# Gathering the expert tiles by token: an inverse slot table in place of a scatter of rows, and twelve steps of six tiles in place of a lead and eight steps of nine

## The chip, the cores and the metric

One NeuronCore of a Trainium2 chip runs the whole layer in one launch. The metric is the device time of that launch in microseconds. The engines are TensorE (PE in the profile, with PEld for its weight loads), VectorE (DVE), ScalarE (ACT), GpSimd (POOL) and SyncE (SP, which here only issues DMAs). Each runs its own list of instructions in order, and semaphores tie the lists together.

## The reference, cut to what matters

The input x is 16 batches of 256 tokens of width 128, all float32. It is layer-normed to xn, and the output is the sum of three parts.

```
xn  = layernorm(x)
out = x + attention_block(xn) + experts(xn)

attention_block(v): h = layernorm(v)*g1+b1; q,k,v_ = h@Wq+bq, h@Wk+bk, h@Wv+bv   # 16 heads of 8, 4 kv heads
                    rope(q,k); softmax over a causal window of 32; v1 = v + (attn@Wo+bo)
                    return v1 + gelu((layernorm(v1)*g2+b2)@Wf1+bf1)@Wf2+bf2        # 128 -> 512 -> 128
experts(v):         scores = v@gate.T (8 experts); the two best, each with its weight from a softmax
                    that keeps only scores within 2% ; for both: w2[e] @ (silu(w1[e]@v) * (w3[e]@v))
```

So each of 4096 tokens goes to two of eight experts (8192 token-expert pairs), and 128 pairs of one expert make a tile. The kernel allots 72 tiles (9216 slots), so that every expert's last tile may be partly empty.

## The kernel before, in words

**Start.** x is loaded, normed and transposed in eight groups of four 128-token tiles; one product for each tile gives q, k, v and the expert scores. DVE then works out the routing in a chain of small operations on tables of 32x8: the best and second-best expert of each token, its rank inside the expert (two PE products with a triangle and with ones), and from these the slot of each pair (`slotf`, line 630; `slot`, line 632). Further DVE work follows: the distances of the scores for the weights (lines 634 to 642), the bias and the rotation of batches 0 and 1 (`add_bias`, `rotate`), the expert of each of the 72 tiles (lines 663 to 667), and the weights (lines 670 to 673).

**Rows to slots.** A DRAM buffer `xs` of 9216 rows of 130 floats is first filled with blank rows (SP, line 343). POOL then sends every row of xn to its two slots: 64 indirect DMAs of 128 rows (`scatter`, line 444). A row carries two numbers behind its 128 values, twice its token number and its second slot, from which the number of the pair can be told later. The rest of a group's rows must be out before `add_bo` adds a bias to them in place.

**Lead.** While POOL does this, seven steps (`LEAD`) do attention only, one batch each.

**Tile steps.** Eight steps follow (`MSTEPS`), each with nine expert tiles (`TILES`) and one batch of attention (batches 7 to 14). A tile on PE is a transposition of its 128 rows (`transpose_xs`), seven 128x128 products for w1 and w3 (`up_products`), and four for w2 (`down_product`); every float32 product is two instructions. ACT does the silu and takes the result out of PSUM (`take_y`); DVE copies the transposed rows (`take_xsT`) and multiplies the two halves (`gated`). `gated` also works out the number of each row's pair (line 759), after waiting for `y_stored`: the store of the tile three before. POOL stores each tile's result by those numbers into `ys` with an indirect DMA (`scatter_y`, line 454). SP loads the next rows (65 KB) and weights (448 KB) into one of three buffers.

**What sets the order.** The five lists are written out by hand: each engine's `step(k, p, m)` puts the parts of batch k, k-1, k-2 and k-3 between the parts of the tiles of step m. Two of the tile steps' pairs run as a loop. In a step PE starts `up_products` of the next tile when `gated` has released the PSUM banks of the last; `down_product` of a tile stands one tile behind, and waits for the copy of the transposed rows two tiles ahead. In the steps from batch 8 on, POOL does the bias and rotation of the batch two ahead, the step of the values (`value_steps`) and, from batch 6, the masked half of the weights (`newer_part`, line 292); in the lead DVE does all of these but `value_steps`.

**Tail.** After the tiles come batch 15 and three steps that finish batches 13 to 15, the dense feed-forward of eight groups of 512 tokens (`up`, line 1190; `gelu`; `down`, line 1201), and the sum: POOL's `resid`, DVE's `add_experts` (line 777, the pairs' rows loaded back from `ys`) and `finish`, then SP's store of the group.

Of the kernel before, what the change touches and what calls it, by code (L numbers as in the profile page):

```python
# [43 lines left out]
LEAD = 7  # L44
TILES = 9
EARLY = LEAD + 1
MSTEPS = B - 1 - LEAD
# [5 lines left out]
assert GROUPS_A == 1 + LEAD  # L53
QKV = (NH + 2 * NKV) * HD
VW = NKV * HD + NKV
XW = D + 2
NO_PAIR = 1e6
NEG = -1e30


def layer(nc, x, wqkv, bqkv, wo, bo, g1, b1, g2, b2, wf1, bf1, wf2, bf2, gate, w13, w2,
          ident, cosf, sinf, older, newer, qmask, vmask, tri, rev, tilegrid, slotgrid, xs, ys, out):
# [4 lines left out]
    with ctx:  # L67
# [8 lines left out]
        xn_sb = sb("xn_sb", [P, NT, XW])  # L76
# [25 lines left out]
        blank_sb = sb("blank_sb", [P, 8, XW])  # L102
        slotgrid_sb = sb("slotgrid_sb", [P, SLOT_TILES])
# [16 lines left out]
        def table(*shape):  # L120
# [19 lines left out]
        slotf = sb("slotf", [P, NT, 2])  # L140
        slot = sb("slot", [P, NT, 2], I32)
# [31 lines left out]
        xsb = sb("xsb", [P, 3, XW])  # L173
        pair = sb("pair", [P, 3], I32)
# [8 lines left out]
        qkv_sb = gT_sb.rearrange("p b c n -> p (b c n)")[:, 0:NT * (QKV + E)].rearrange("p (t c) -> p t c", c=QKV + E)  # L183
# [13 lines left out]
        zeros_set, pool_consts, consts_set = sem("zeros_set"), sem("pool_consts"), sem("consts_set")  # L197
        xs_zeroed = sem("xs_zeroed")
# [8 lines left out]
        dist_ready, slots_ready, experts_ready, mult_ready = (sem("dist_ready"), sem("slots_ready"),  # L207
                                                              sem("experts_ready"), sem("mult_ready"))
# [3 lines left out]
        rope_parts_dve, rope_ready_dve = sem("rope_parts_dve"), sem("rope_ready_dve")  # L212
        vt_ready, vbd_ready, own_psum, older_psum, own_kept = (sem("vt_ready"), sem("vbd_ready"),
                                                               sem("own_psum"), sem("older_psum"), sem("own_kept"))
        chosen, rowmax_ready, shifted, pO_ready, pO_ready_dve, dv_ready = (
            sem("chosen"), sem("rowmax_ready"), sem("shifted"), sem("pO_ready"), sem("pO_ready_dve"), sem("dv_ready"))
# [5 lines left out]
        scattered = [sem(f"scattered{i}") for i in range(GROUPS_A)]  # L222
# [6 lines left out]
        pair_ready, y_waited, pairs_in = sem("pair_ready"), sem("y_waited"), [sem(f"pairs_in{i}") for i in range(4)]  # L229
# [3 lines left out]
        N_SMALL = 18  # L233
# [4 lines left out]
                                                    "y_ready", "bo_added"))}  # L238
# [34 lines left out]
        def early(b):  # L273
            return isinstance(b, int) and b < EARLY

        def rope_count(b):

            return (rope_ready_dve, b + 1) if early(b) else (rope_ready, b + 1 - EARLY)

        def in_lead(b):  # L280
            return isinstance(b, int) and b < LEAD - 1

        def part_count(b):

            return (pO_ready_dve, b + 1) if in_lead(b) else (pO_ready, b + 2 - LEAD)

        def newer_part(ops, eng, b):
            ready = pO_ready_dve if in_lead(b) else pO_ready
            eng.wait_ge(pT_ready, 2 * b + 2)
            if some(b):  # L290
                eng.wait_ge(pv_psum, b)
            ops.tensor_tensor(pO.rearrange("p n g q -> p (n g) q"), pT.rearrange("p n g q -> p (n g) q"),  # L292
                              bc(newer_sb.rearrange("p (a q) -> p a q", a=1), [P, NBLK * G, WIN]), ALU.mult).then_inc(ready, 1)

        def add_bias(ops, eng, b):
            eng.wait_ge(qkv_scaled, b + 1)
            if some(b):
                eng.wait_ge(heads_psum, b)
# [26 lines left out]
        def _(sp):  # L325
# [15 lines left out]
            for r0 in range(0, SLOT_TILES, 8):  # L341
                n = min(8, SLOT_TILES - r0) * XW
                sp.dma_start(xz[:, r0 * XW:r0 * XW + n], blank_sb.rearrange("p r d -> p (r d)")[:, 0:n]).then_inc(xs_zeroed, 16)
# [23 lines left out]
            for p in range(3):  # L367
                load_slots(0, p)
# [1023 lines left out]
```

## Time and profile before

| | us |
|---|---|
| median of 3 runs (565.1 to 574.54) | 567.14 |
| profiled execution, its time | 567.99 |
| profiled execution, its span | 566.1 |
| mean granted clock of TensorE, share of full speed | 0.891 |

| engine | busy us | share of the span |
|---|---|---|
| PE | 453.2 | 80% |
| DVE | 365.5 | 65% |
| POOL | 297.5 | 53% |
| ACT | 236.6 | 42% |

The span runs from the first to the last instruction; 1.9 us of the execution lie outside it. The span's four stages are told apart by their first PE instructions in the trace: the start, up to the first scores; the lead; the tile steps from the first product with expert weights; the tail from the first product of the dense feed-forward. A busy share is a mean over all of them.

### The profile page before, as it was taken

What the parts mean: (1) busy time and instruction counts of PE and PEld (TensorE: products, weight loads), DVE (VectorE), ACT (ScalarE), POOL (GpSimd) and SP (SyncE); (2) the same over time, 40 slices, a digit from 0 to 9 for tenths busy, and PEclk for the clock granted to TensorE, in tenths of its full rate; (3) what the DMA queues carried; (4) which work ended last, traced back from release to release, by engine and by line L of the source; (5) the groups of instructions that cost most, each with busy time, mean ns of one, the idle gap of its engine ahead of it and who ended that gap; (6) DMA issues with size and microseconds to landing.
All of it is one profiled execution on the core that took longest, in us unless ns stands there. A gap on an engine that the chain in (4) does not pass through costs nothing.

```text
span 566.1 us, 11471 instructions
## 1 busy us (share of the span) xinstructions
PE 453.2 (80%) x3246; PEld 414.6 (73%) x3247; DVE 365.5 (65%) x979; ACT 236.6 (42%) x519; POOL 297.5 (53%) x401
## 2 busy tenths in 40 slices
PE   3912237987878988998889889888989899997977
PEld 2802236977867987897779889888989797673757
DVE  7778158887875747667576477575675664145785
ACT  2682215233441544545534534445345355553210
POOL 4617727676771645736555457357464545704530
PEclk9965669577776999999998999989999899988979
DMA  7951401010111444544444444434535440402132
GB/s 214 343 203 44 133 34 39 28 35 33 39 33 39 146 150 129 163 133 147 139 127 130 137 145 151 141 124 132 162 130 166 126 164 3 149 1 82 31 111 76
DMA packets 40716, 63.87 MB, mean 113 GB/s; under 512 B 6990, under 2 KB 27218, under 8 KB 40544
## 3 DMA queue, kind: packets, MB, share of 16 engines
q1 hardware_dynamic: 35456, 54.65, 31.0%
q0 software_dynamic: 4352, 8.47, 4.5%
q8 instruction: 24, 0.39, 0.3%
q10 hardware_dynamic: 864, 0.20, 0.2%
q14 instruction: 20, 0.16, 0.1%
HBM read 47.95 MB, written 15.87 MB: 113 GB/s over the span
## 4 chain that ended last, share of the span: by engine, by line
PE 51%; DVE 20%; issue 12%; POOL 5%; DMA 4%; another core or an unknown queue 3%; ACT 3%; DVEq 0%; POOLq 0%; ACTq 0%
PE bank L1163 15%; PE bank L1176 7%; PE bank L1127 5%; PE bank L1201 5%; DMA scratch_ys<-ysb,pair 4%; PE bank L1190 4%; PE bank L1126 4%; PE bank L1104 3%; PE bank L1091 2%; DVE inter L767 2%; PE bank L1137 2%; DVE pT L704 2%; DVE x_sb L777 2%; DVE xn_sb L560 1%
## 5 line engine op out<-in xcount | busy, mean ns | idle before, releaser
L1163 PE MATMUL bank<-xsT,w_sb 128*128 128x128 f32 x1008 | 133.0, 286 | 28.9 <-DVE inter L767 27.4
L1163 PEld LDWEIGHTS bank<-xsT,w_sb 128*128 128x128 f32 x1008 | 122.7, 198 | 35.7 <-issue 33.1
L454 POOL DMA_INDIRECT scratch_ys<-ysb,pair x72 | 75.2, 1044 | 30.8 <-issue 21.4
L444 POOL DMA_INDIRECT scratch_xs<-xn_sb,slot x64 | 66.5, 1038 | 31.3 <-issue 17.7
L1176 PE MATMUL bank<-w_sb,inter 128*128 x576 | 79.9, 282 | 2.4 <-DVE xsT L751 1.0
L751 DVE COPY xsT<-bank 128x128 f32<-128x128 f32 x72 | 20.9, 290 | 89.4 <-PE bank L1152 89.4
L1176 PEld LDWEIGHTS bank<-w_sb,inter 128*128 128x128 f32 x576 | 70.0, 192 | 4.5 <-issue 3.8
L249 POOL TENSOR_TENSOR spare_sb<-eps_sb 128x1 f32<-128x1 f32 x87 | 17.8, 204 | 101.4 <-ACT ysb L959 98.7
L959 ACT ACTIVATE ysb<-bank 128x128 f32<-128x128 f32 x72 | 19.9, 276 | 111.6 <-PE bank L1176 111.4
L1127 PE MATMUL bank<-dv,pO 128*128 128x36 f32 x256 | 56.4, 307 | 3.7 <-ACT h2T_sb L917 3.7
L1104 PE MATMUL bank<-kT,qbd 128*128 128x128 f32 x224 | 36.7, 311 | 20.7 <-DVE S L690 19.8
L1127 PEld LDWEIGHTS bank<-dv,pO 128*128 128x128 f32 x256 | 46.6, 227 | 5.3 <-issue 5.3
L759 DVE SCALAR_TENSOR_TENSOR pair<-xsb,slotgrid_sb 128x1 int32<-128x1 f32 x72 | 43.8, 608 | 9.8 <-DMA scratch_ys<-ysb,pair 9.7
L1104 PEld LDWEIGHTS bank<-kT,qbd 128*128 128x128 f32 x224 | 32.4, 221 | 22.5 <-DVE S L690 20.9
L1126 PE MATMUL bank<-vbd,pT 128*128 128x36 f32 x224 | 47.6, 300 | 0.0
L1091 PE MATMUL bank<-kT,qbd 128*128 128x128 f32 x256 | 40.4, 308 | 4.6 <-issue 3.9
L940 ACT ACTIVATE S<-bank 128x512 f32<-128x512 f32 x32 | 19.2, 599 | 55.9 <-DVE pT L704 42.0
L1091 PEld LDWEIGHTS bank<-kT,qbd 128*128 128x128 f32 x256 | 36.7, 220 | 6.9 <-issue 6.0
L1126 PEld LDWEIGHTS bank<-vbd,pT 128*128 128x128 f32 x224 | 41.1, 228 | 0.7 <-issue 0.7
L767 DVE TENSOR_TENSOR inter<-bank,act 128x384 f32<-128x384 f32 x72 | 40.2, 558 | 1.0
L292 POOL TENSOR_TENSOR pO<-pT,newer_sb 128x1024 f32<-128x1024 f32 x10 | 23.6, 2362 | 31.5 <-DVE pT L704 31.3
L952 ACT ACTIVATE act<-bank 64x128 f32<-64x128 f32 x72 | 19.4, 270 | 48.6 <-PE bank L1163 36.9
(148 smaller groups left out, 855.2 us busy)
## 6 DMA issues: line engine op xcount, KB each, us to landing
w_sb<-in_w SPq DMA_DIRECT2D x72, 448.0 KB
scratch_xs<-blank_sb SPq DMA_DIRECT2D x9, 520.0 KB, 5.8
xsb<-scratch_xs SPq DMA_DIRECT2D x72, 65.0 KB
w_sb<-scratch_ys SPq DMA_DIRECT2D x8, 512.0 KB, 4.2
w_sb<-in_w SPq DMA_DIRECT2D x1, 2048.0 KB, 11.0
out_dram<-x_sb SPq DMA_DIRECT2D x8, 256.0 KB, 2.4
scratch_ys<-ysb,pair POOLq DMA_INDIRECT x72, 2.8
scratch_xs<-xn_sb,slot POOLq DMA_INDIRECT x64
```

Of the source, the lines that this page charges most:

```text
L292: ops.tensor_tensor(pO.rearrange("p n g q -> p (n g) q"), pT.rearrange("p n g q -> p (n g) q"), bc(newer_sb.rearrange("p (a q) -> p a q", ...
L444: nc.gpsimd.indirect_dma_start(xs, bass.IndirectOffsetOnAxis(ap=slot[:, t, c:c + 1], axis=0), xn_sb[:, t, :], None).then_inc(scattered[g], 16)
L454: nc.gpsimd.indirect_dma_start(ys, bass.IndirectOffsetOnAxis(ap=pair[:, i % 3:i % 3 + 1], axis=0), ysb[:, i % 3, :], None, bounds_check=2 ...
L759: nc.vector.scalar_tensor_tensor(pair[:, b:b + 1], xsb[:, b, D + 1:XW], slotgrid_sb[:, ds(j, 1)], xsb[:, b, D:D + 1], ALU.is_equal, ALU.ad ...
L767: nc.vector.tensor_tensor(inter[:, p, 0:FULL], h3_bank[:, 0:FULL], act1[:, p, 0:FULL], ALU.mult).then_inc(inter_ready, 1)
L1091: last = nc.tensor.matmul(bank[0][:, i * GW:(i + 1) * GW], qbd[:, p, n].rearrange("p h q -> p (h q)"), kT[:, p, :, (n + 1) * WIN:(n + 2) * ...
L1104: last = nc.tensor.matmul(bank[1][:, i * GW:(i + 1) * GW], qbd[:, p, n].rearrange("p h q -> p (h q)"), kT[:, p, :, n * WIN:(n + 1) * WIN], ...
L1126: nc.tensor.matmul(to, pT[:, n].rearrange("p g q -> p (g q)"), vbd[:, p, n, :], start=True, stop=False)
L1127: last = nc.tensor.matmul(to, pO[:, n].rearrange("p g q -> p (g q)"), dv[:, p, n, :], start=(n == 0), stop=True)
L1163: last = nc.tensor.matmul(to[:, c % EC * P:(c % EC + 1) * P], w13_sb[:, i % 3, c * P:(c + 1) * P], xsT[:, p, :], start=True, stop=True)
L1176: last = nc.tensor.matmul(y_bank[:, 0:D], inter[:, p, c * P:(c + 1) * P], w2_sb[:, ds(at + c * P, P)], start=(c == 0), stop=(c == EC - 1))
L1201: last = nc.tensor.matmul(bank[6 + i % 2][:, t * D:(t + 1) * D], gT[i % 4][:, c, t * P:(t + 1) * P], wf2_sb[:, c, :], start=(c == 0), stop ...
```

## The change

- `LEAD` is gone. There are twelve tile steps of six tiles, each with one batch (0 to 11), and batches 12 to 15 stand in the tail. Seventy-two tiles as before.
- The scatter of rows, the blank rows, `xs`, and the two extra columns are gone. xn is stored once, in eight DMAs of 256 KB (SP), and each tile's 128 rows are gathered from it by token number with an indirect DMA on POOL (`gather_x`), three tiles ahead.
- The table of tokens by slot is made on chip. For chunks of 8 of the 64 columns of slots, DVE writes two one-hots, of the slot's place in its tile (128 wide) and of its tile (72 wide), multiplies the second by the pair's number plus one, and PE adds up 64 products of the two in one bank. From it DVE works out `token` and `pair` for all 72 tiles at once.
- So `gated` has neither the line on `pair` nor the wait for `y_stored` (ACT's `take_y` still has its own).
- `newer_part`, `value_steps`, `add_bias` and `rotate` are DVE's in all steps. POOL keeps the gathers, the stores of results, `rstd2_of`, `add_bo` and `resid`.
- The distances (8 linked DVE operations and a last one) and the weights' end move from the start to behind step 0 and step 1, and ACT's exponential of the distances with them.
- In the tail the parts of the feed-forward and of the sum are spread over the steps of batches 12 to 18 by tables.

```diff
-LEAD = 7
-TILES = 9
-MSTEPS = B - 1 - LEAD
+TILES = 6
+MSTEPS = 12
...
+UP_AT = {(MSTEPS, 0): (0, (0, 1)), (MSTEPS, 1): (0, (2, 3)), (MSTEPS, 2): (1, (0, 1)), (MSTEPS, 4): (1, (2, 3)),
+         (MSTEPS + 1, 0): (2, (0, 1)), (MSTEPS + 1, 3): (2, (2, 3)),
...
+DOWN_AT = {(MSTEPS, 3): 0, (MSTEPS, 5): 1, (MSTEPS + 1, 5): 2, (MSTEPS + 2, 3): 3, (MSTEPS + 2, 5): 4, (MSTEPS + 3, 5): 5,
+           (MSTEPS + 5, 0): 6, (MSTEPS + 6, 6): 7}
+EXPERTS_AT = {(MSTEPS + 3, 4): 0, (MSTEPS + 4, 1): 1, (MSTEPS + 4, 3): 2, (MSTEPS + 4, 5): 3, (MSTEPS + 5, 1): 4, (MSTEPS + 5, 3): 5,
+              (MSTEPS + 6, 4): 6, (MSTEPS + 6, 5): 7}
...
+            for g in range(GROUPS_A):
+                sp.wait_ge(xn_ready, g + 1)
+                sp.dma_start(xnv[:, 4 * g:4 * g + 4, :], xn_sb[:, 4 * g:4 * g + 4, :]).then_inc(xn_stored, 16)
...
+            def gather_x(j):
+                if j == 0:
+                    pool.wait_ge(tokens_ready, 1)
+                    pool.wait_ge(xn_stored, 16 * GROUPS_A)
+                if j >= 3:
+                    pool.wait_ge(xsT_psum, j - 2)
                 nc.gpsimd.indirect_dma_start(
+                    xsb[:, j % 3, :], None, xn, bass.IndirectOffsetOnAxis(ap=token[:, j:j + 1], axis=0)).then_inc(slots_in[j % 3], 16)
+
+            def scatter_y(j):
+                if j == 0:
+                    pool.wait_ge(pairs_known, 1)
+                pool.wait_ge(y_ready, j + 1)
+                nc.gpsimd.indirect_dma_start(ys, ... pair[:, j:j + 1] ...)
...
+            def step(k, m=None):
+                for i in range(TILES):
+                    if m is not None and within(TILES * m + i + 3):
+                        gather_x(TILES * m + i + 3)
+                    if m is not None and some(TILES * m + i):
+                        scatter_y(TILES * m + i - 1)
+                    if i == 0 and exists(k - 3):
+                        rstd2_of(k - 3)
+                    if i == 3 and exists(k - 1):
+                        add_bo(k - 1)
...
+            def place(c):
+                q, cols = c % 2, slice(8 * c, 8 * c + 8)
+                if c >= 2:
+                    dve.wait_ge(hot_used, c - 1)
+                nc.vector.tensor_tensor(hotlo[:, q], iota (128 wide), slotlo[:, cols], ALU.is_equal)
+                shape = [P, 8, SLOT_TILES]
+                link(nc.vector.tensor_tensor(hothi[:, q], iota (72 wide), slothi[:, cols], ALU.is_equal))
+                nc.vector.tensor_tensor(hothi[:, q], hothi[:, q], order_sb[:, cols], ALU.mult).then_inc(hot_ready, 1)
...
+            for c in range(CHUNKS):        # PE, CHUNKS = 8
+                pe.wait_ge(hot_ready, c + 1)
+                for i in range(8):
+                    last = nc.tensor.matmul(bank[5][:, 0:SLOT_TILES], hotlo[:, c % 2, i, :], hothi[:, c % 2, i, :], ...)
+                last.then_inc(hot_used, 1)
...
             def gated(m, i, p):
-                dve.wait_ge(slots_in[b], 16 * (TILES // 3 * m + i // 3 + 1))
-                if some(TILES // 3 * m + i // 3):
-                    dve.wait_ge(y_stored[b], 16 * (TILES // 3 * m + i // 3))
-                nc.vector.scalar_tensor_tensor(pair[:, b:b + 1], xsb[:, b, D + 1:XW], slotgrid_sb[:, ds(j, 1)],
-                                               xsb[:, b, D:D + 1], ALU.is_equal, ALU.add).then_inc(pair_ready, 1)
...
             def step(k, p, m=None):        # DVE, in order
+                tile(0); weights_T(k - 1, 0); weights_T(k - 1, 1); newer_part(k - 1)
+                tile(1); values(k, p); value_steps(k, p); values_T(k + 1); h2_of(k - 3)
+                tile(2); shift(k, 0)
+                tile(3); shift(k, 1)
+                tile(4); add_bias(k + 2); rotate(k + 2)
+                tile(5); residual(k - 2); norm(k - 1)
```

The DVE step, the second indirect DMA and the operands with broadcasts are written shorter here than in the file.

## Rows read from the trace of the kernel before

**Rows 1.** Windows: start:end, its us, engines' busy us (instructions), PEclk, DMA share, GB/s.
```profile
112.00:128.00 16.00, 13.49 (x80) 12.86 (x79) 14.02 (x33) 6.25 (x14) 12.23 (x14) 0.73 0.12 39
205.00:242.00 37.00, 33.11 (x280) 31.55 (x279) 24.42 (x60) 16.79 (x42) 21.08 (x31) 1.00 0.49 144
```

**Rows 2.** Timeline of PE, first instructions of stages: start us, us, instruction [idle before <-releaser].
```profile
54.78 2.04 PE L1091 MATMUL bank<-kT,qbd 128*128 128x128 f32 x8 [3.48 <-issue]
...
100.24 2.07 PE L1104 MATMUL bank<-kT,qbd 128*128 128x128 f32 x8 [2.57 <-DVE S L690]
...
174.89 1.44 PE L1163 MATMUL bank<-xsT,w_sb 128*128 128x128 f32 x5 [1.30 <-DVE xsT L751]
...
204.75 1.80 PE L1163 MATMUL bank<-xsT,w_sb 128*128 128x128 f32 x14 [1.55 <-DVE inter L767]
...
242.11 1.80 PE L1163 MATMUL bank<-xsT,w_sb 128*128 128x128 f32 x14 [0.85 <-DVE inter L767]
...
476.50 1.88 PE L1190 MATMUL bank<-h2T_sb,wf_sb 128*128 128x512 f32 x4
```

**Rows 3.** Chain that ended last: start us, us, what ended it.
```profile
63.85 11.55 another core or an unknown queue
...
207.92 0.97 PE bank L1176 x8
208.89 1.56 PE bank L1163 x14
210.45 0.11 PE bank L1152
...
236.81 3.85 DMA scratch_ys<-ysb,pair
...
485.52 3.57 PE bank L1201 x32
```

**Rows 4.** Timeline of DVE in the tile step.
```profile
218.08 2.80 DVE L759 SCALAR_TENSOR_TENSOR pair<-xsb,slotgrid_sb 128x1 int32<-128x1 f32 x1
```

**Rows 5.** Timeline of POOL in the same step.
```profile
218.47 2.36 POOL L292 TENSOR_TENSOR pO<-pT,newer_sb 128x1024 f32<-128x1024 f32 x1
...
231.21 0.89 POOL L300 TENSOR_TENSOR qkb<-gT_sb,bqkv_sb 128x320 f32<-128x320 f32 x1
...
235.78 0.72 POOL L318 TENSOR_TENSOR kr<-ra,rb 128x256 f32<-128x256 f32 x1
```

**Rows 6.** Groups by line: busy us, mean ns of one, idle us before, its releasers.
```profile
L454 POOL DMA_INDIRECT scratch_ys<-ysb,pair x72 | 75.2, 1044 | 30.8 <-issue 21.4 <-POOL spare_sb L249 8.7
L759 DVE SCALAR_TENSOR_TENSOR pair<-xsb,slotgrid_sb 128x1 int32<-128x1 f32 x72 | 43.8, 608 | 9.8 <-DMA scratch_ys<-ysb,pair 9.7
L767 DVE TENSOR_TENSOR inter<-bank,act 128x384 f32<-128x384 f32 x72 | 40.2, 558 | 1.0
L765 DVE TENSOR_TENSOR inter<-bank,act 64x128 f32<-64x128 f32 x72 | 21.2, 295 | 4.8 <-ACT act L953 1.8 <-issue 0.9
L751 DVE COPY xsT<-bank 128x128 f32<-128x128 f32 x72 | 20.9, 290 | 89.4 <-PE bank L1152 89.4
```

**Rows 7.** Lines 444 and 454 alone: min/median/max ns, first to last; landing us.
```profile
L444 POOL DMA_INDIRECT scratch_xs<-xn_sb,slot x64: 957/962/1840, 43.2 to 159.3; - x64
...
DMA to landing us min/median/max: 2.1/2.8/5.1
```

**Rows 8.** Timeline of DVE in the start and the lead's first step.
```profile
41.25 0.69 DVE L630 TENSOR_REDUCE slotf<-h2T_sb 128x64 f32<-128x512 f32 x1
...
47.00 0.48 DVE L300 TENSOR_TENSOR qkb<-gT_sb,bqkv_sb 128x320 f32<-128x320 f32 x1
...
49.22 0.42 DVE L318 TENSOR_TENSOR kr<-ra,rb 128x256 f32<-128x256 f32 x1
...
54.22 0.68 DVE L663 TENSOR_TENSOR pO<-grid_sb,cnt 128x504 f32<-128x504 f32 x1
...
84.48 1.23 DVE L292 TENSOR_TENSOR pO<-pT,newer_sb 128x1024 f32<-128x1024 f32 x1
```

More of the change, by code:

```diff
@@ L518, in resid @@
+            for j in range(3):
+                gather_x(j)
+            for m in range(MSTEPS):
+                step(m, m)
+            scatter_y(SLOT_TILES - 1)
             def resid(i):
@@ new lines, in pair_weights, with add_bias @@
+            def pair_weights():
+                dve.wait_ge(route_exp, 1)
+                link(nc.vector.tensor_tensor(tmp, dist, keep, ALU.mult))
+                for c in range(2):
+                    link(nc.vector.tensor_reduce(mult[:, :, c], tmp[:, c], AX.X, ALU.add))
+                nc.vector.reciprocal(mult, mult).then_inc(mult_ready, 1)
+            def add_bias(b):
+                dve.wait_ge(qkv_scaled, b + 1)
+                if some(b):
+                    dve.wait_ge(heads_psum, b)
+                rows = ds(b * TPB, TPB)
+                nc.vector.tensor_tensor(qkb, qkv_sb[:, rows, 0:160],
+                                        bc(bqkv_sb[:, 0:160].rearrange("p (a c) -> p a c", a=1), [P, TPB, 160]), ALU.add)
+                nc.vector.tensor_tensor(vb, bc(qkv_sb[:, rows, 160:QKV].rearrange("p t (a c) -> p t a c", a=1), [P, TPB, G, 32]),
+                                        bc(bqkv_sb[:, 160:QKV].rearrange("p (a b c) -> p a b c", a=1, b=1), [P, TPB, G, 32]),
+                                        ALU.add).then_inc(qkv_biased, 1)
@@ L790, in step, with tile, tail, at @@
             def step(k, p, m=None):
[L792 to L796 removed]
+                def tile(i):
+                    if m is not None and within(TILES * m + i + 1):
+                        take_xsT(m, i + 1, (i + 1) % 2)
                     if m is not None:
[L798 to L801 removed]
+                        gated(m, i, i % 2)
+                def tail(i):
+                    if (k, i) in FINISH_AT:
+                        finish(FINISH_AT[k, i])
+                    if (k, i) in EXPERTS_AT:
+                        add_experts(EXPERTS_AT[k, i])
+                def at(i):
+                    if isinstance(k, int):
+                        tail(i)
+                tile(0)
                 if exists(k - 1):
@@ L853, in _ @@
[L853 to L867 removed]
+            take_xsT(0, 0, 0)
@@ L870, in _ @@
+            step(0, 0, 0)
+            pair_distances()
+            step(1, 1, 1)
+            pair_weights()
+            step(2, 0, 2)
+            with dve.Fori(0, (MSTEPS - 4) // 2) as i:
+                step(2 * i + 3, 1, 2 * i + 3)
+                step(2 * i + 4, 0, 2 * i + 4)
+            step(MSTEPS - 1, 1, MSTEPS - 1)
+            dve.wait_ge(mult_ready, 1)
+            for k in range(MSTEPS, B + 3):
+                step(k, k % 2)
         @block.scalar
@@ L979, in products, with tail @@
                         take_y(m, i)
+                def tail(i):
+                    if isinstance(k, int) and (k, i) in UP_AT:
+                        gelu(*UP_AT[k, i])
                 gates(0)
@@ L1292, in _ @@
             pe.wait_ge(qbd_ready, 1)
-            for k in range(LEAD):
-                step(k, k % 2)
+            pe.wait_ge(pool_consts, 1)
             pe.wait_ge(experts_ready, 1)
```

522 lines of the change are left out of this document (202 added, 320 removed).

## The prediction, made before the changed kernel was run

> **What bounds the kernel now.** I read the windows first, then PE's timeline at the stage borders, then the chain of waits through one tile step, then the costliest groups. PE's first scores stand at 54.78, its first product with expert weights at 174.89, its first product of the dense feed-forward at 476.50 [rows 2]. So the span of 566.1 us is a start of 54.8, a lead of 120.1, tile steps of 301.6 and a tail of 89.6.
>
> In the lead PE runs at 0.73 of its clock while DVE is busy 14.02 of 16 us [rows 1]: seven steps of attention alone, bound by DVE's chain and PE's low clock. The chain has a hole of 11.55 us there that nothing in the profile explains, right after one of 4.90 [rows 3]; without these 16.5 a lead step takes (120.1 - 16.5) / 7 = 14.8 us.
>
> A tile step takes 242.11 - 204.75 = 37.36 us [rows 2]. PE is busy 33.11 of 37.00, DVE 24.42, POOL 21.08 [rows 1]: PE is the bound, with 3.9 us of idle time. Two things make that. DVE's one-column operation on `pair` (line 759) lasts 2.80 us at 218.08, until POOL's `newer_part` of 2.36 us, begun at 218.47, has ended [rows 4, 5]; its mean over 72 is 608 ns [rows 6]. And POOL's bias and rotation of a batch (231.21 to 236.50) hold up a store of results, which the chain then follows for 3.85 us because `gated` waits for it [rows 3, 5].
>
> **The tile step after.** On PE a tile is 1.56 + 0.11 + 0.97 = 2.64 us [rows 3]; nine are 23.8, so a batch of attention is 37.4 - 3.9 - 23.8 = 9.7. Six tiles and a batch: 15.8 + 9.7 = 25.5. DVE: 24.4, less nine operations on `pair` (5.5), less three tiles of copy and gates at 0.290 + 0.295 + 0.558 (3.4) [rows 6], plus `newer_part` at 1.23, bias and rotation at 2.64 (47.00 to 49.64) and `value_steps`, which DVE has never run, at the 0.42 of the like-sized line 318 [rows 8]: 19.8. It stays below PE, about 3.3 us per tile against 4.3. POOL: 21.08, less nine stores of 1.04, `newer_part` 2.36 and the rotation 5.3, leaves 4.0; twelve indirect DMAs at 1.04 and the 0.43 ahead of each (30.8 / 72) [rows 6] add 17.7, together 21.7. PE stays the bound, and both causes of its idle time go. I take 26.2 for a step: 25.5, and 0.7 for hand-overs. Half of that is ACT, where the queries and the second half of the scores now stand in one gap ahead of a silu. The ends are 25.5 (no idle time) and 28.5 (25.5 at the share of 33.11 / 37.00 of now, for DVE is fuller than it was).
>
> **New waits.** `gather_x` waits for a transposition of three tiles before; behind it on POOL stands the store of an earlier tile, and for that, three tiles on, ACT's `take_y`. An indirect DMA lands after 2.8 us, at most 5.1 [rows 7]; three tiles are 13 us, less a tile's wait in POOL's list and 1.5 of issue, so 7 are left. I cost it at nothing; if that cover went, each late microsecond of a gather would be PE's. SP loses 72 row loads and their waits; its first load of weights still waits for the table of experts.
>
> **The start.** The slots are there at 41.94 [rows 8]. Then: four small operations, 0.9 (at most 0.69 each); eight chunks, each a one-hot of 1024 columns at 1.23 and two operations of 576 at 0.68 x 576 / 504 = 0.78, so 2.79 and 22.3 in all; the table of experts, about 2; three small ones, 0.6. Tokens stand at 67.8. Behind them wait POOL's first gather, SP's weights (just before) and batch 0: 0.8 for pairs and constants, 7.8 from batch 0's bias to its first scores (47.00 to 54.78) [rows 2, 8], 0.8 for the first tile's transposition and copy. First expert product at 77.2. That holds if PE keeps up. It has 64 products: at its high clock 0.22 each (1.56 / 7) [rows 3], 14 in all; at the low one, which the lead shows for four products in 2.07 [rows 2], 0.52 each, 33 from 45.6 on, and the first product at 88.7. I take 80, nearer the DVE end: PE's list is full from the second chunk, and the clock was 1.00 wherever it was kept full in the tile steps [rows 1].
>
> The stores of xn (eight of 256 KB for nine blank ones of 520 KB) and the load of w2 behind them end well before 77: nothing. The distances (nine operations of some 0.43) and the weights' end (2) are no longer in the start; between steps 0, 1 and 2 they hold DVE, and ACT waits in front of a silu with them. PE loses some 5 of the 6.5. Steps 0 to 2 lack the later parts of earlier batches, some 5 back; 2 for the first step's low clock remain.
>
> **The tail** has three more batches (12 to 14). At the low end they cost PE's work alone, 3 x 9.7 = 29; at the high end a lead step each, 3 x 14.8 = 44. I take 32, near the low end, because the feed-forward (a `down` of 3.57 for each of eight groups [rows 3], an `up` like it) stands between their parts, and the sum of the experts is spread out too: 89.6 + 32 = 121.6.
>
> **Sum:** 80 + 2 + 12 x 26.2 + 121.6 = 518.0, against 566.1; 1.9 lie outside the span, so 519.9 against the profiled 567.99. That execution is 0.85 above the median of 567.14, so I forecast **519**. The start costs 25, the tail 32, the tile steps 15; the lead gives 120.
>
> **A rule that speaks against it.** The 64 indirect DMAs of the lead took 957 ns at least and 962 in the median [rows 7], beside a DVE that did the same `newer_part` and rotation and was busy 14.02 of 16 [rows 1]. So no DVE work of that kind held POOL's descriptors up. The Trainium skill (SBUF — State Buffer, "Who interferes with whom") says that a DVE instruction with two SBUF inputs and a GpSimd instruction that reads SBUF share an interface, and that the second fully blocks. Line 759 behind `newer_part` agrees with it; the lead's DMAs don't show it. The rival below prices it for DMAs.
>
> **Rivals.**
> - *POOL becomes the bound, slower.* Place: the twelve indirect DMAs of a step, behind DVE's long operations. If each waited 1.0 us, as line 759 waited out its 2.36, a DMA takes 2.47 with its gap, POOL's step 12 x 2.47 + 4.0 = 33.6, and the time is 519 + 12 x 7.4 = 608. It decides from (26.2 - 4.0) / 12 = 1.85 us per DMA on, and is slower by 2% from 2.26. Rows 7 speak against it; that no row has gathers and stores in one list speaks for it. 4%.
> - *DVE and the hand-overs become the bound.* DVE has 19.8 of 26.2 us in one in-order list that PE meets twice per tile. At 28.5 a step: 519 + 28 = 547. 18%.
> - *The start is dearer.* The products at the low clock (+9), or the hole of 16.5 again, since the first weights are loaded in the same way: 528 to 536, both 544. 12%.
> - *The lead is not removed but moved.* Attention steps in the tail at 14.8 (+12) on top of the 547: 559 to 570, no change. 6%.
> - *The forecast*, 504 to 533: 60%.
>
> **Range.** A measurement of this kernel can tell about 2%, 11.3 us, from no change: faster is under 555.8, slower over 578.5. Low end: start 77.2, steps at 25.5, tail with 29 less 5 for the gaps of now: some 501, of which I keep 504. The high end, 550, takes in the second and third rival. Faster 60 + 12 + 16 = 88%, same 8%, slower 4%.
>
> **What would show it.** First expert product near 80; step period near 26 with PE's busy share over 0.95, no DVE operation in the tile stretched beyond its median, POOL's DMAs at 1.0 us; the tail some 121 long. Wrong if a step is over 28 (then which engine releases `up_products`: DVE late by its own list, or a gather landing late), if PE's one-hot products end long after DVE's last chunk, or if PE's clock falls in the tail's steps.

## The result and the profile after

The changed kernel takes 522.09 us (median of 10 runs, 519.73 to 523.0) beside 570.92 for the kernel before in the same sessions (10 runs, 565.1 to 574.54): a ratio of 0.917, 95% interval 0.913 to 0.920. Ratios here and below compare fast executions with fast ones, since some run at a lower clock and take longer, so a ratio can differ by up to 0.005 from the quotient of the two medians. The forecast was 519, range 504 to 550, with 0.88 on faster. The profiled execution took 521.58 with a span of 519.8 and a mean granted clock of 0.921, where before it was 567.99, 566.1 and 0.891.

| part of the span | before | forecast | after |
|---|---|---|---|
| start, to the first attention scores (before) or the first expert product (after) | 54.8 | 80 | 83.2 |
| lead | 120.1 | 0 | 0 |
| tile steps, to the first dense product | 301.6 | 316.4 | 318.6 |
| tail | 89.6 | 121.6 | 118.0 |
| span | 566.1 | 518.0 | 519.8 |

First the windows of after (start:end, its us, busy us of PE, PE's weight loads, DVE, ACT and POOL with their instructions, granted clock, DMA share, GB/s): the one-hot products of the start, and one tile step of the loop.

```profile
45.66:73.24 27.58, 27.58 (x128) 27.38 (x128) 20.00 (x25) 0.00 (x0) 0.00 (x0) 0.50 0.02 6
...
215.22:241.01 25.79, 24.72 (x213) 23.96 (x213) 19.86 (x51) 14.11 (x32) 14.74 (x16) 1.00 0.43 136
```

The second row answers to the second of [rows 1]. PE was busy 33.11 of 37.00 us and is now busy 24.72 of 25.79: its idle time fell from 3.9 to 1.1 us a step. The first row is the surprise: for 27.58 us PE had no gap at all, and the granted clock was 0.50 from end to end.

The costliest groups of after (line, engine, operation, tiles, count, busy us, mean ns, idle us before and what ended it):

```profile
L1136 PE MATMUL bank<-xsT,w_sb 128*128 128x128 f32 x1008 | 133.6, 286 | 13.5 <-DVE inter L741 11.0
...
L401 POOL DMA_INDIRECT scratch_ys<-ysb,pair x72 | 77.4, 1074 | 126.6 <-ACT ysb L925 117.5
L394 POOL DMA_INDIRECT xsb<-scratch_xn,token x72 | 73.5, 1021 | 70.7 <-DVE token L572 45.1
...
L739 DVE TENSOR_TENSOR inter<-bank,act 64x128 f32<-64x128 f32 x72 | 21.2, 295 | 38.0 <-ACT act L919 32.9
```

The 144 indirect DMAs take 1.02 and 1.07 us, as the stores of before did [rows 6], and POOL waits for ACT's results in front of its stores, 117.5 us in all: it is the one that waits. DVE waits for ACT's silu (line 919) ahead of its gates.

The ends of PE's timeline of after (start us, us, instruction, idle before and its releaser): the start and the tail.

```profile
45.66 27.58 PE L1038 MATMUL bank<-hothi,hotlo 128*128 128x72 f32 x128 [8.92 <-DVE hothi L553]
77.38 0.47 PE L1051 MATMUL bank<-ident_sb,qr 128*128 128x128 f32 x1 [4.13 <-DVE kr L629]
...
82.24 0.45 PE L1125 MATMUL bank<-ident_sb,xsb 128*128 128x128 f32 x1 [3.32 <-ACT qbd L894]
83.17 3.19 PE L1136 MATMUL bank<-xsT,w_sb 128*128 128x128 f32 x14 [0.48 <-DVE xsT L730]
...
401.77 1.88 PE L1163 MATMUL bank<-h2T_sb,wf_sb 128*128 128x512 f32 x4
...
481.63 0.41 PE L1087 MATMUL bank<-ident_sb,h 128*128 128x128 f32 x2 [3.81 <-issue]
...
504.77 0.69 PE L1087 MATMUL bank<-ident_sb,h 128*128 128x128 f32 x2 [6.29 <-DVE h L718]
506.12 5.46 PE L1163 MATMUL bank<-h2T_sb,wf_sb 128*128 128x512 f32 x8 [0.66 <-ACT h2T_sb L879]
```

Twice in the tail PE stands still, 3.81 us without a releaser that the profile shows and 6.29 us for DVE, and the eight products behind the second wait take 5.46 us: the granted clock is 0.51 from 482.2 to 488.9 us and 0.50 from 502.5 to 509.2. The periods of the twelve steps, from one step's first expert product to the next (the steps count from 0), are 23.5, 31.0, then 25.8 to 25.9 for all but two: 29.8 in step 9, and 27.8 in the last, up to the first dense product.

### The profile page after: what moved, and what is told of

Its sections match the earlier page's. It is cut to its first block, busy times and chain, and to the rows that moved or that the text cites. A ratio compares the mean times of both kernels' runs of the same rounds, so it can differ in the third digit from the quotient of the medians.

```text
span 519.8 us, 11263 instructions
## 1 busy us (share of the span) xinstructions
PE 449.3 (86%) x3374; PEld 415.5 (80%) x3375; DVE 381.8 (73%) x1019; ACT 249.3 (48%) x532; POOL 224.4 (43%) x252
## 4 chain that ended last, share of the span: by engine, by line
PE 58%; issue 15%; ACT 13%; DVE 10%; POOL 2%; another core or an unknown queue 1%; DVEq 0%; ACTq 0%; POOLq 0%
PE bank L1136 18%; PE bank L1149 11%; PE bank L1100 5%; PE bank L1163 5%; PE bank L1099 4%; PE bank L1174 4%; PE bank L1065 3%; ACT qbd L894 3%; PE bank L1078 3%; DVE inter L741 2%; ACT gT_sb L871 2%; ACT act L919 2%; ACT L918 2%; DVE x_sb L751 1%; PE bank L1110 1%
## 5 line engine op out<-in xcount | busy, mean ns | idle before, releaser
L401 POOL DMA_INDIRECT scratch_ys<-ysb,pair x72 | 77.4, 1074 | 126.6 <-ACT ysb L925 117.5
L394 POOL DMA_INDIRECT xsb<-scratch_xn,token x72 | 73.5, 1021 | 70.7 <-DVE token L572 45.1
L1100 PE MATMUL bank<-dv,pO 128*128 128x36 f32 x256 | 50.2, 280 | 1.3 <-ACT h2T_sb L879 1.3
L739 DVE TENSOR_TENSOR inter<-bank,act 64x128 f32<-64x128 f32 x72 | 21.2, 295 | 38.0 <-ACT act L919 32.9
L1100 PEld LDWEIGHTS bank<-dv,pO 128*128 128x128 f32 x256 | 40.4, 198 | 2.6 <-issue 2.6
L888 ACT ACTIVATE kT<-bank 32x256 f32<-32x256 f32 x64 | 23.7, 371 | 38.5 <-issue 38.0
L918 ACT ACTIVATE act<-bank 64x128 f32<-64x128 f32 x72 | 19.3, 268 | 35.3 <-PE bank L1136 22.2
L919 ACT ACTIVATE act<-bank 128x384 f32<-128x384 f32 x72 | 35.3, 491 | 0.9
L1163 PE MATMUL bank<-h2T_sb,wf_sb 128*128 128x512 f32 x64 | 33.9, 658 | 1.7 <-ACT gT_sb L934 1.0
L1038 PE MATMUL bank<-hothi,hotlo 128*128 128x72 f32 x128 | 27.6, 422 | 8.9 <-DVE hothi L553 8.9
L1038 PEld LDWEIGHTS bank<-hothi,hotlo 128*128 128x128 f32 x128 | 27.4, 333 | 9.6 <-DVE hothi L553 9.6
L1065 PE MATMUL bank<-kT,qbd 128*128 128x128 f32 x256 | 33.9, 275 | 0.0
L1078 PE MATMUL bank<-kT,qbd 128*128 128x128 f32 x224 | 32.1, 284 | 1.1 <-DVE S L662 1.1
```

The lines of the kernel that those rows point to most:

```text
L394: nc.gpsimd.indirect_dma_start(xsb[:, j % 3, :], None, xn, bass.IndirectOffsetOnAxis(ap=token[:, j:j + 1], axis=0)).then_inc(slots_in[j % ...
L401: nc.gpsimd.indirect_dma_start(ys, bass.IndirectOffsetOnAxis(ap=pair[:, j:j + 1], axis=0), ysb[:, j % 3, :], None, bounds_check=2 * NTOK - ...
L919: nc.scalar.activation(act1[:, p, 0:FULL], h1_bank[:, 0:FULL], ACT.Silu).then_inc(silu_ready, 1)
L1038: last = nc.tensor.matmul(bank[5][:, 0:SLOT_TILES], hotlo[:, c % 2, i, :], hothi[:, c % 2, i, :], start=(c == 0 and i == 0), stop=(c == CH ...
L1065: last = nc.tensor.matmul(bank[0][:, i * GW:(i + 1) * GW], qbd[:, p, n].rearrange("p h q -> p (h q)"), kT[:, p, :, (n + 1) * WIN:(n + 2) * ...
L1078: last = nc.tensor.matmul(bank[1][:, i * GW:(i + 1) * GW], qbd[:, p, n].rearrange("p h q -> p (h q)"), kT[:, p, :, n * WIN:(n + 1) * WIN], ...
```

## The experiments

My theory had two halves: the lead's attention went into PE's shadow, and the tile step lost its idle time because POOL's long tensor operations went to DVE. Four runs change the kernel before, two undo parts of the change, and five follow the waits that the new trace shows.

**1. `newer_part` alone moved to DVE in the kernel before.**

```diff
-                if exists(k - 1) and not in_lead(k - 1):
-                    newer_part(nc.gpsimd, pool, k - 1)
...
-                    if in_lead(k - 1):
-                        newer_part(nc.vector, dve, k - 1)
+                    newer_part(nc.vector, dve, k - 1)
```

> The kernel before, with newer_part (2.36 us on POOL in [rows 5]) on DVE in every step, where the lead's steps already have it (1.23 us); nothing else is changed. Theory A (part of the gain is POOL's relief: while POOL runs its long two-input operations, DVE's own stand behind them, the 2.80 us of L759 in [rows 4], and the attend products wait): each of the 8 tile steps loses about 2 us of its 37.0, so about -16 us, ratio about 0.97. Rival (the stall is covered by PE's own work, and the whole gain of the change is the merged lead): within 3 us of the kernel before, ratio 0.995 to 1.005.

555.22 us against 570.62, ratio 0.975 (0.969 to 0.981): -15 us. Over five tile steps, PE's products with expert weights waited 9.3 us for DVE's gates instead of 19.3; the two rows are the same group, first in the kernel before and then in this run.

```profile
L1163 PE MATMUL bank<-xsT,w_sb 128*128 128x128 f32 x630 | 82.5, 284 | 19.4 <-DVE inter L767 19.3
```

```profile
L1160 PE MATMUL bank<-xsT,w_sb 128*128 128x128 f32 x630 | 84.3, 288 | 10.0 <-DVE inter L765 9.3
```

So the wait fell by 2.0 us a step. The stretched operation of [rows 4] is gone with it: the longest operation on `pair` takes 0.91 us here, where it took 2.80. The steps gained less than the wait did: the eight took 291.0 us instead of 301.6, or 1.3 us each. The rest of the traced execution's gain is 4.5 us in the lead, where the edit changes nothing, and 2.4 in the tail.

**2. All of the change's POOL relief in the kernel before** (`newer_part`, `value_steps`, `add_bias`, `rotate` on DVE).

```diff
-            return isinstance(b, int) and b < EARLY
+            return True
...
-                if exists(k):
-                    value_steps(k, p)
...
-                if exists(k + 2) and not early(k + 2):
-                    add_bias(nc.gpsimd, pool, k + 2)
-                    rotate(nc.gpsimd, pool, k + 2)
```

> The kernel before, with newer_part, value_steps, add_bias and rotate on DVE in every step, so that POOL keeps only its row transfers and the small operations; lead, scatter and nine-tile steps stay. Theory A: PE idles 3.9 us of each 37.0 us tile step, and most of it is POOL's work in DVE's way; up to 3.9 x 8 = 31 us go, ratio 0.945 to 0.97, and what is left of the 46 us of the change came from the lead. Rival 1 (POOL's relief is all of it): ratio 0.92. Rival 2 (DVE takes 5 us more per step and becomes late itself): ratio 0.99 to 1.02.

556.12 us, ratio 0.970 (0.962 to 0.978): -14.5 us by the medians, no better than the first experiment, and at the weak edge of the theory. In the execution that was traced (span 557.3), the tile steps did what was expected: 274.8 us in all instead of 301.6, and 32.8 to 33.5 us in five of the first seven periods, where the kernel before has 35.5 to 39.6. PE's wait for the gates is down to 0.7 us in two steps:

```profile
L1156 PE MATMUL bank<-xsT,w_sb 128*128 128x128 f32 x252 | 31.7, 277 | 0.7 <-DVE inter L760 0.7
```

But its lead had grown: the first expert product came at 192.5 instead of 174.89. The hole at the lead's start, of which the prediction's [rows 3] show 11.55 us, was longer here. Waits of ACT between 55 and 100 us of this run (engine, tile and line, releaser: us in total, times, longest; "remote" is a releaser that the profile does not show):

```profile
ACT S L933 <- remote: 27.7, 1, 27.7
ACT kT L919 <- remote: 5.9, 1, 5.9
```

So in this execution 27 us were gained in the steps and 18 lost again in the lead, most of it in a wait that has no row of its own. The other executions have no trace; a median that fell by 14.5 would fit a smaller loss of the same kind. That asked for the next two runs.

**3. The kernel before without the scatters of rows.**

```diff
-                for t in (4 * g + i for i in tiles):
-                    for c in range(2):
-                        nc.gpsimd.indirect_dma_start(xs, ..., xn_sb[:, t, :], None).then_inc(scattered[g], 16)
+                pass
...
+            for r0 in range(0, 64, 8):
+                sp.dma_start(yz[:, r0:r0 + 8, :], blank_sb[:, :, 0:D]).then_inc(ys_zeroed, 16)
```

> The kernel before without the 64 scatters of rows (left out: the experts' input rows stay blank, so what follows is timed on blanks; the second scratch array is filled with zeros early instead). Theory A: the seven steps of the lead are bound by DVE (14.02 us of 16 busy in [rows 1]), so they stay at about 14.8 us each, 103.6 us in all, and only the hole of about 16.5 us between the lead and the first products can go: -10 to -17 us, ratio 0.97 to 0.98. Rival (the scatters on POOL, 8 per step at about 1.5 us, pace the lead): the steps fall towards 11 us, another -27 us, ratio 0.92 to 0.93.

544.51 us, ratio 0.957 (0.950 to 0.963): -26 us, between the two. This kernel leaves work out: the experts get blank rows, whose results are not stored. The executions lie between 537.5 and 548.9, and the traced one is the shortest, with a span 30.5 below that of before: 25.1 in the lead and 6.0 in the tile steps. The hole is gone: the same two waits of ACT were 11.1 and 5.9 us on "remote" in the kernel before, and are here

```profile
ACT S L937 <- PE bank L1088: 2.4, 1, 2.4
ACT S L941 <- DVE S L692: 2.2, 1, 2.2
ACT kT L923 <- PE bank L1076: 0.7, 1, 0.7
```

The first expert product came at 149.96, 24.9 us earlier; 16.5 of that is the hole. The other 8 came from the lead's steps, which after a first one of 10 us took 13.8 to 16.5 us each (from one exp of ACT to the next) and now take 11.3 to 15.9. DVE still fills them: in the window of [rows 1] it is busy 14.50 of 16 us now, with POOL at 2.43. The theory had the bound of the lead right and missed these 8; the rival's 11 us a step did not come.

**4. Both: no scatters, and POOL's relief.** The edits of 2 and 3 together.

> The kernel before without the scatters of rows (left out as before: the experts work on blank rows, the second scratch array is filled with zeros early) and with newer_part, value_steps, add_bias and rotate on DVE. The question is what the whole gain of POOL's relief is worth where the lead's holes cannot hide it. Theory: the holes belong to the scatters and go with them, as they did when these alone were left out, and the tile steps fall to the 33.1 us that they had with this work on DVE: a start of 54.9, a lead of 95, eight steps of 33.1 (265), a tail of 89.6 and 1.9, in all 506 us. Rival (moving the work to DVE lengthens the lead by itself, and the relief is worth the 17 us that it gave alone): 545 - 17 = 528 us.

517.7 us, ratio 0.902 (0.897 to 0.906). Neither number: the tile steps took 274.7 us where 265 were expected, as one of them was 39.7 and the first and the last 34.5; the others were 32.8 to 33.6. Start 55.8, lead 97.1, tail 90.0. The steps of experiment 2, which leaves nothing out, took 274.8, so the blank rows show no effect there. The relief is therefore worth 301.6 - 274.7 = 27 us in the steps, or 21 beside the 295.6 of experiment 3, and the rival's 17 falls. This run also splits the change's account; see below.

**5. `newer_part` back on POOL in the changed kernel.**

```diff
+                    if i == 0 and exists(k - 1):
+                        newer_part(k - 1)
                     if i == 0 and exists(k - 3):
                         rstd2_of(k - 3)
```

> The changed kernel with newer_part back on POOL, behind the first store of a step (one part of the change undone). Theory A: POOL's operation takes about 2.4 us instead of 1.23 on DVE, stands behind a store that waits for ACT, and holds DVE's two-input operations; PE's attend products come later: +1 to +2 us for each of the 12 steps, +12 to +24 us over the changed kernel's 522, ratio to the kernel before 0.94 to 0.96. Rival (POOL is busy 43% and has room, DVE gains 1.2 us per step): within 3 us of 522, ratio 0.91 to 0.92.

545.21 us, ratio to the kernel before 0.955 (0.951 to 0.959): +23 us over the changed kernel, at the theory's upper end. In the traced executions 17.4 us of it are in the tile steps and 5.9 in the tail, where no gathers are left. From the third on, the steps take 27.1 to 29.8 us. The rows of POOL in one step show where it comes from (start us, us, instruction, idle before):

```profile
198.89 1.02 POOL L401 DMA_INDIRECT scratch_ys<-ysb,pair  x1 [2.74 <-ACT ysb L927]
199.90 2.41 POOL L417 TENSOR_TENSOR pO<-pT,newer_sb 128x1024 f32<-128x1024 f32 x1
202.21 0.43 POOL L383 TENSOR_TENSOR ve<-mv,eps_sb 128x2 f32<-128x2 f32 x1
202.72 0.92 POOL L386 TENSOR_TENSOR rstd<-ve,nhalf_sb 128x2 f32<-128x2 f32 x1
203.84 1.10 POOL L394 DMA_INDIRECT xsb<-scratch_xn,token  x1 [0.20 <-issue]
205.25 1.02 POOL L401 DMA_INDIRECT scratch_ys<-ysb,pair  x1 [0.30 <-issue]
```

The gather at 203.84 stands behind `newer_part` and the variance (the rows `ve` and `rstd`); in the changed kernel the variance alone stands there, so it is some 2.4 us later. From there POOL works on without a longer pause than 0.31 us until 210, and is late all the same: PE's transposition of that tile waits 0.15 us for the gather, DVE's copy of it, at 211.11, has waited 3.63 us for a releaser that the profile does not show, and PE's products behind it 1.90. From the third step on, PE waited 11.7 us for such copies, and 0.2 in the changed kernel. One operation of 2.4 us cost 1.5 us a step on average, with POOL busy 31.6 of 55 us.

**6. All four operations back on POOL in the changed kernel.** `value_steps` behind the third tile's transfers and `add_bias`, `rotate` behind the fourth's.

> The changed kernel with newer_part, value_steps, add_bias and rotate (from the third batch on) on POOL, as the tile steps before had them. Theory (POOL's relief is a condition of the merged steps: with newer_part alone they already went from 25.8 to 27.4 and more): POOL's 12.3 us of transfers a step and some 10 us of these operations leave it nearly no room in 25.8 us, stores and gathers wait behind them, and a step takes 30 us or more: 522 + 50 = 570 us or more, no faster than the kernel before. Rival (the 1.6 us of newer_part were its place behind a store, and the others, which POOL can do early, cost nothing more): 541 to 548 us.

554.61 us, ratio 0.977 (0.970 to 0.984): +32.5. Both numbers missed: the three other operations cost 9 us more, where the theory had 25 or more and the rival nothing. From the third on, the steps take 28.0 to 29.0 us, but for one of 30.7 and the last of 30.6. DVE shows where a part of it lies; its small multiplication of the values (`vbd`), which reads two operands of SBUF, in this run and then in the changed kernel:

```profile
L669 DVE TENSOR_TENSOR vbd<-vt,vmask_sb 128x256 f32<-128x256 f32 x16 | 23.6, 1475 | 0.0
```

```profile
L645 DVE TENSOR_TENSOR vbd<-vt,vmask_sb 128x256 f32<-128x256 f32 x16 | 8.8, 550 | 0.0
```

The indirect DMAs took 1003 and 1042 ns beside it, no more than the 1021 and 1074 of the changed kernel. The Trainium skill (SBUF — State Buffer, "Who interferes with whom") has one port pair shared by DVE and GpSimd, locked for a whole instruction; the stretched `vbd` agrees, and the DMAs' unchanged times show no such lock on them here. From step 5 on, `vbd` starts some 0.36 us behind `newer_part` and ends 0.29 us behind it, in step 5 at 232.87 and 235.22 beside 232.52 and 234.93. Line 759 in [rows 4] also ended with `newer_part` of [rows 5], but had started 0.39 us ahead of it, so that there the first of the two to start was the one that waited. In experiment 5 `vbd` took 1.3 us as well, so not all of it belongs to the three other operations; where the rest of their 9 us lies is not shown.

**7. The operands of the one-hot products exchanged.**

```diff
-  matmul(bank[5][:, 0:SLOT_TILES], hotlo[:, c % 2, i, :], hothi[:, c % 2, i, :], ...)
+  matmul(bank[5][0:SLOT_TILES, 0:P], hothi[:, c % 2, i, :], hotlo[:, c % 2, i, :], ...)
...
+            nc.tensor.transpose(bank[4][:, 0:SLOT_TILES], by_tile, ident_sb[0:SLOT_TILES, 0:SLOT_TILES]).then_inc(turned, 1)
```

> The changed kernel with the operands of the 64 one-hot products exchanged (the tile one-hots stationary, the slot one-hots streamed, 128 columns a product instead of 72); the table then comes out transposed, and one copy on DVE and one more PE transposition, about 1 us, turn it. The forecast took the full clock for this stretch and the trace showed 0.50 throughout. If the stretch is granted 1.00 in this order, a product takes about 0.25 us as 128-column products do in the tile steps, DVE's 2.72 us a chunk set the pace, the tokens are known at about 67 + 1 us instead of 73.8, and the whole takes about 516 us. If it is granted 0.50 again, a product takes about 0.455 us (3.19 us for seven), 29.1 us in all, and with the turning the whole takes about 524.5 us.

516.63 us, ratio 0.906 (0.902 to 0.910): -5.5 us, the first case. Windows of the first chunk, the second up to its end, and the other six:

```profile
45.64:48.24 2.60, 2.60 (x12) 2.60 (x13) 2.51 (x3) 0.00 (x0) 0.00 (x0) 0.50 0.00 0
48.24:51.05 2.81, 2.81 (x22) 2.57 (x20) 1.71 (x2) 0.00 (x0) 0.00 (x0) 0.84 0.00 0
51.05:67.04 15.99, 11.80 (x96) 10.39 (x96) 15.33 (x21) 0.00 (x0) 0.00 (x0) 1.00 0.01 2
```

The granted clock is 0.50 at first, as in the changed kernel, and 1.00 from the third chunk on; PE then waits for DVE, which is busy 15.33 of 15.99 us. At 0.50 a product, two instructions, takes 0.43 us in either order (2.60 / 6 here), and at 1.00 it takes 0.25 (11.80 / 48): what the exchange changed is the clock. Which part of the exchange did that, the wider stream or the narrower block, no run shows. The first expert product came at 77.62, with the turning of the table in it; the prediction's end for a start bound by DVE was 77.2.

**8. The first batch's heads ahead of the ranks.**

```diff
+            dve.wait_ge(bias_ready, 1)
+            add_bias(0)
+            rotate(0)
             dve.wait_ge(ranks_psum, 1)
...
+            heads(0)
             for c in range(CHUNKS):
                 pe.wait_ge(hot_ready, c + 1)
```

> The changed kernel with the first batch's bias and rotation (add_bias(0), rotate(0): 2.7 us on DVE) ahead of the ranks, its head transposes on PE ahead of the one-hot products, ACT's keys and queries beside those, and values_T(0), add_bias(1), rotate(1) in DVE's waits for PE between and behind the chunks. Theory (in the changed kernel the first expert product at 83.17 us waits for heads, keys and queries that begin only when the tokens are known at 73.8): DVE's chain gets 0.7 us later, then the tokens' gather alone is left, about 1 us to issue and 2.1 to land, so the first product comes at about 78.7 and the whole at 522 - 4.5 = 517.5 us. Rival (what is late there is the gather itself, or the work put into DVE's waits delays the one-hots by as much): 521 to 524 us.

519.17 us, ratio 0.910 (0.906 to 0.915). The first expert product came at 80.36, 2.8 us earlier and not 4.5. What is late now is the gather: the tokens start at 74.25, POOL's first gather at 75.33, and PE's transposition of the gathered tile 5.71 us after its last one-hot product:

```profile
79.43 0.45 PE L1129 MATMUL bank<-ident_sb,xsb 128*128 128x128 f32 x1 [5.71 <-DMA xsb<-scratch_xn,token]
```

The theory's place was right; its price of a gather, 3.1 us, was too low: from the tokens at 74.25 to this row it is 5.2.

**9. `pair_distances` ahead of step 0.**

```diff
+            pair_distances(0)
             take_xsT(0, 0, 0)
+            pair_distances(1)
             step(0, 0, 0)
-            pair_distances()
             step(1, 1, 1)
```

> The changed kernel with pair_distances (ten operations, 4.65 us on DVE between step 0 and step 1) moved ahead of step 0, where DVE waits 0.92 and 3.40 us for PE. Theory (step 1 takes 31.0 us instead of 25.8 since DVE hands over its tiles late and PE's clock then falls): step 1 falls to about 26, less 0.4 us in the first tile, the whole to 517.5 us. Rival (step 1 is long for another reason, such as code or clock at the change of step): 521 to 524 us.

516.72 us, ratio 0.906 (0.902 to 0.910): -5.4. Step 1 takes 25.2 us instead of 31.0, at a granted clock of 1.00 instead of 0.89, and step 0 24.6 instead of 23.5. The rival falls.

**10. Another order in the tail.**

```diff
-DOWN_AT  (MSTEPS + 5, 0): 6
+DOWN_AT  (MSTEPS + 5, 5): 6
-FINISH_AT  (MSTEPS + 3, 5): 5, (MSTEPS + 5, 4): 6
+FINISH_AT  (MSTEPS + 4, 0): 5, (MSTEPS + 6, 3): 6
-EXPERTS_AT  (MSTEPS + 4, 5): 3, (MSTEPS + 5, 1): 4, (MSTEPS + 5, 3): 5
+EXPERTS_AT  (MSTEPS + 4, 4): 3, (MSTEPS + 6, 1): 4, (MSTEPS + 6, 2): 5
-RESID_AT  MSTEPS + 5: (7,)
+RESID_AT  MSTEPS + 6: (7,)
```

> The changed kernel with its tail in another order: finish(5) behind the weights of the last batch instead of ahead of them, add_experts(3) earlier, add_experts(4), (5) and finish(6) behind the last h2 instead of ahead of the last residual, the last residual sums on POOL behind the last variance, the seventh group's down products behind the last projection. Theory (PE's two waits of 3.81 and 6.29 us for DVE, and the halved clock behind each, are DVE's order and no lack of time: DVE is 69% busy in the tail): the first falls by about 2.9, the second by about 6, and the last up products are spared the low clock; the whole comes to about 512 us. Rival (DVE is short of time in the tail, and what is put off ends later than finish(7)): 519 to 524 us.

511.81 us, ratio 0.899 (0.895 to 0.903): -10.3. The tail is 108.3 us long instead of 118.0. PE's waits for the two transpositions fell from 3.81 and 6.29 us to these, and the last eight products to 3.95 us:

```profile
477.54 0.41 PE L1087 MATMUL bank<-ident_sb,h 128*128 128x128 f32 x2 [2.41 <-issue]
...
492.88 0.44 PE L1087 MATMUL bank<-ident_sb,h 128*128 128x128 f32 x2 [0.41 <-DVE h L718]
493.97 3.95 PE L1163 MATMUL bank<-h2T_sb,wf_sb 128*128 128x512 f32 x8 [0.66 <-ACT h2T_sb L879]
```

The first fell by 1.4 and not 2.9: DVE's `newer_part` of the last batch, now beside a sum on POOL, took 1.81 us there instead of 1.22.

**11. The four faster edits together** (7 to 10; values_T(0), add_bias(1) and rotate(1) stay behind the tokens).

> The changed kernel with all four of the edits that each came out faster: the one-hot operands exchanged, the first batch's heads ahead of the ranks, pair_distances ahead of step 0, and the tail's new order. If the gains are independent (each sits in a wait of its own): the tokens are known at about 68.7 us, the first expert product follows some 6 us later as it did with the heads moved, at about 75 instead of 83.2, so -8.4; step 1 loses 5.8 and step 0 gains 1, so -4.8; the tail -10.3; together 522.1 - 23.5 = 498.6 us. If the two edits of the start share their gain (the gather sets the first product by either): 502 to 505 us.

498.5 us, ratio 0.875 (0.871 to 0.880): 23.6 us below the changed kernel. The total is the expected one, its parts are not quite. The first expert product came at 76.95, not 75, since PE's first transposition again waits for the gather; the steps up to the first dense product take 310.1 instead of 318.6, and 3.7 of these 8.5 are step 9, which took 26.1 this time; the tail, 111.2, gave 6.8 and not 10.3.

## Why the prediction was right, and where it was not

**The account.** Experiment 4 is a half-way point: it has no scatters and POOL's relief, but the lead of before. Its span of 517.6 is 48.5 below the 566.1 of before: 23 in the lead (120.1 to 97.1), 27 in the tile steps (301.6 to 274.7), and 1.3 lost in start and tail. From there to the changed kernel, the start grows by 27.4, which is the price of the inverse table; the lead of 97.1 goes, the steps grow by 43.9 and the tail by 28.0, so merging the lead gains 25.2, which is what is left over and has no run of its own. Together 23 + 27 + 25 - 27 - 1.3 = 46 us, within the rounding. The two middle states leave work out or come from another execution, so each term is good to a few microseconds.

**The lead.** The prediction booked its 120 us as gained and 15 and 32 as given back in steps and tail; it was 120.1, 17.0 and 28.4. It read the lead as bound by DVE and the 16.5 us as a hole without a cause. The first holds in the main: without the scatters DVE is busy 14.50 of 16 us (experiment 3), though the steps lost 8 us with them. The hole went with the scatters; so the removal of the scatters was worth 23 us, which the prediction did not tell from the merging.

**The tile step.** 26.2 forecast, with 25.5 as PE's floor and 0.7 for hand-overs; measured 25.8, PE busy 24.72 and idle 1.07, so two small errors cancel. Both causes that it named for the 3.9 us of idle time were real: `newer_part` took 2.0 us of PE's wait out of a step, and 1.3 us of its time (experiment 1), and with bias and rotation off POOL as well the nine-tile step reached 33 us (experiment 2), which is PE's busy time in [rows 1]. The hand-over that it laid on ACT, where the queries and half of the scores stand ahead of a silu, is in the groups of after (DVE waits 32.9 us for line 919 in all, and PE 11.0 for DVE's gates).

**POOL.** Forecast 21.7 us a step, measured 14.7. The term "1.04 and 0.43 ahead of each" was too large: the gap between two indirect DMAs is 0.30 us in the timeline of POOL, and it is no busy time. That is 5.2 of the 7.0. The 4.0 for the rest was too large too: it still held `value_steps` (0.74 us), which the change takes off POOL, and nine small operations ahead of the stores. The first rival, that DVE's operations hold up the indirect DMAs, did not come: they are not stretched. Experiment 5 shows how near POOL was to being late, though. One in-order list holds stores that wait for ACT and gathers that PE waits for; 2.4 us more in it cost 17 us of the steps.

**The extra of the first steps.** +2 was forecast. Measured against 25.8 a step it is +9.0: step 1 is 5.2 longer, step 9 is 4.0 longer, the last 2.0 longer, and step 0 only 2.3 shorter, not the 5 that steps 0 to 2 were to give back. The 5 us of distances in front of step 1 were in the sum and were right (experiment 9: -5.4); what was too large is what the sum took back for them. Steps 1 and 9 are over 28, which the prediction gave as a sign of being wrong. The error was hidden by the step's 0.4 us, 12 times.

**The start: the step that failed.** "PE's list is full from the second chunk, and the clock was 1.00 wherever it was kept full in the tile steps" did not hold. The list was full for 27.58 us and the granted clock stayed at 0.50, and "one-hot products end long after DVE's last chunk" was a sign that the prediction itself gave for being wrong. Nor did the step follow from the prediction's own terms: at the high clock it had 14 us of products beside 22.3 of DVE's, which does not fill PE's list. That the size came out near was luck, 83.2 for 80: a second term erred the other way, as a product at the low clock took 0.43 us (27.58 / 64), not the 0.52 taken from four 128-column products. Experiment 7 gives the step its missing run: at a granted 1.00 the start is bound by DVE, and the first product stands at 77.6, the prediction's other end.

**The tail.** 121.6 forecast, 118.0 measured: three more batches cost 28.4 us and not 32. The sum booked 29 for PE's work and 3 for waits; PE's busy time grew by 22.5 us (76.64 of 89.6 before, 99.17 of 118.0 after) and its idle time by 5.9. So a batch's work in the tail, 9.7 in the sum, was 7.5, the waits were larger, and the two errors cancel in part. Why a batch is cheaper there than in a tile step is not shown. That the clock fell behind PE's two waits of 10.1 us in all is another sign that the prediction gave for being wrong; experiment 10 took 7.3 of these 10.1 out. The order of the feed-forward changed too, and no run undid that alone.

**Open.** What ACT and DVE wait for in the holes that the profile lays on a releaser it does not show. In the lead they went with the scatters. One of 3.12 us on ACT, at 336.35 in step 9 of the changed kernel, was there without any:

```profile
336.35 0.28 ACT L925 ACTIVATE ysb<-bank 128x128 f32<-128x128 f32 x1 [3.12 <-remote]
```

Behind it the granted clock is 0.51 for 6.9 us, and the step takes 29.8. In experiments 7 and 10 ACT has the same wait, of 3.1 us, in step 9, at a granted clock of 1.00, and the step takes 27.0; in experiment 11 it is not there, and the step takes 26.1. So of the 4.0 us that this step is over, about 1.2 belong to the wait, by that comparison, and the rest to the clock behind it. What the wait is for stays open.

## What to carry to other kernels

Price a stage from the engine that sets its end, and then look at each in-order list for an instruction that waits for another engine and stands ahead of one that others wait for: `newer_part` on POOL took 2.4 us of a list that was 57% busy, and cost 17 us in twelve steps. When small work is laid into a wait, give it the wait that ends last (step 0, the gather), and order the tail by what the last product needs. A full list is no warrant for the full clock: read the granted clock of the row that is most like the new work in shape, and keep the other level in the range.

## What was not expected of the hardware

With 72 columns streamed through a 128 x 128 block, 64 float32 products kept PE busy for 27.58 us at a granted 0.50, that is 1.2 GHz. With the operands exchanged, 128 columns through 128 x 72, the granted clock was 0.50 in the first chunk and 1.00 (2.4 GHz) from the third on, although PE then waited 0.63 us ahead of a chunk and was busy 11.80 of 15.99 us.

A first gather, which nothing covers, took 5.2 us from the tokens to the transposition on PE in experiment 8, of which POOL's start took 1.1 and the instruction 1.2; in the steps of the changed kernel, with three tiles of cover, no wait of PE for a gather's DMA was seen.
